# Start-up loads of a fused one-core kernel dealt anew among the issuing engines

## The chip, the cores and the metric

One Trainium2 chip; the kernel runs on one core. The metric is device time in microseconds, the median of three runs. The profile comes from one further execution with the hardware profiler on.

## What is computed

Eight samples of 128 tokens with 128 features pass through four layers, all float32. Cut to what matters:

```python
# layer 0: one of three small networks per sample, chosen by an integer; exact GELU
out_nr  = gelu(x @ w1_nr + b1_nr) @ w2_nr + b2_nr
out_tsr = gelu(x @ w1_tsr + b1_tsr) @ w2_tsr + b2_tsr
out_sr  = gelu(gelu(x @ w1_sr + b1_sr) @ w2_sr + b2_sr) @ w3_sr + b3_sr
x = layernorm(x + pick(itok_B_0_2, out_nr, out_tsr, out_sr)) * gamma + beta
# layer 1: layernorm, normalised over tokens, styled by a subject, then 2 of 8 experts per token
h   = over_tokens(layernorm(x) * ln_g + ln_b)
hyp = relu(subj_emb[itok_B_6_14] @ hyp_w1 + hyp_b1) @ hyp_w2 + hyp_b2
sty = relu(hyp @ sty_w1 + sty_b1) @ sty_w2 + sty_b2
h   = h * (softplus(sty[:, :D]) + 1e-8) + sty[:, D:]
x   = x + sum_over_top2(gate * (relu(h @ exp_w1 + exp_b1) @ exp_w2 + exp_b2))
# layer 2: adapter of width 32, its matrix chosen by an integer (itok_B_0_15), residual, layernorm
# layer 3: rotates pairs of features by the sample's two angles (theta, phi)
```

## The kernel before, in words

The program is written by hand, engine by engine, with semaphores (`wait_ge`). Work is cut by samples: the front (layer 0 and the norms of layer 1) runs in three parts, `FRONT = ((0, 2), (2, 4), (4, 8))`, called part 0, 1 and 2 here. The experts then run as 18 slots of a half or a quarter of the tokens and one expert (`SLOTS`), each of four chunks of the hidden layer; the adapter and the last norm are woven into the last slots.

The order on each engine is the order in which its function is written. What matters here is the start:

- **Loads.** SyncE (L401 to L413) issues `wl0[:, 0:4]` (the first matrices of layer 0), the two loads of L404 (`xf`, the input of part 0 and of part 1, 128 KB each), `cst` (the identity), `xf` of part 2, `rowp` (norm factors, spread over the partitions), and the expert and small weights. ScalarE (L517 to L520) issues `colt` (biases), `wl0[:, 4:9]` and the first 648 columns of `wsm`, the style weights. GpSimd (L462, L463) issues `intb`, the three rows of integers, and `angb`, the angles; both are spread over 128 partitions (`partition_broadcast`). SyncE's loads go through the queue q1 of the profile, ScalarE's through q10, GpSimd's through q0.
- **TensorE** (from L1291) multiplies zeros nine times (`spare_products`, L1185), waits for `wl0[:, 0:4]` and the first `xf`, does four first-layer products of part 0 (`first`, L1131), the second layer (`second`, L1139), then waits for the second `xf` and does two first-layer products of part 1. `branch_parts(0)` (L1149 to L1152) needs `cst`, `xb` and `w2m`, and `style_product(0)` (L1173) needs the style weights and `onehot_s`.
- **VectorE** (from L1009) waits for the integers, and makes out of them the masks `msk` (L699), the biases `l0_b2` (L706 to L708), `xb` (L714), the masked matrices `w2m` (L721) and `onehot_s` (L731). The same for part 1 follows, then the first step of the style and the norm of part 0. `rowp` is first used at L792.
- **ScalarE** applies GELU to the products (L531), loading its function tables in between.
- **GpSimd** has, after its two loads and a memset, only the inverse roots of the norms (L472), then the adds of gated expert outputs into `x2T` (`add_out`, a DMA that adds, L483) and the picks of adapters. The angles are first read at L912, behind the fourth gated output of VectorE's program.

```python
            pe.wait_ge(warm_set, 1)
            spare_products(STYLE_BANK, 9, warm)
            pe.wait_ge(ld_wl0a, 16)
            pe.wait_ge(ld_xf[0], 16)
            for n in range(4):
                first(0, n)
            pe.wait_ge(ld_wl0b, 16)
            second(0)
            pe.wait_ge(ld_xf[1], 16)
            first(1, 0)
            first(1, 1)
            pe.wait_ge(ld_cst, 16)
            branch_parts(0)
            pe.wait_ge(ld_style, 16)
            style_product(0)
```

Of the kernel before, what the change touches and what calls it, by code (L numbers as in the profile page):

```python
# [13 lines left out]
P = 128  # L14
# [63 lines left out]
W_COLS = {}  # L78
# [35 lines left out]
def build(nc, x_feat, cols, ints, angles, w_l0, w_small, rows, w1, w2, consts, out):  # L114
    ctx = ExitStack()
    with ctx:
        def sb(name, shape, dt=F32):
            return ctx.enter_context(nc.sbuf_tensor(name, shape, dt))

        def sem(name):  # L120
            return ctx.enter_context(nc.semaphore(name))
# [13 lines left out]
        wsm = sb("wsm", [P, W_ALL])  # L135
        rowp = sb("rowp", [P, 4, D])
        cst = sb("cst", [P, K_ALL])
        intb = sb("intb", [P, 3, NB], I32)
        angb = sb("angb", [P, 2, NB])
# [130 lines left out]
        def flat(t3, g):  # L270

            return t3[:, gs[g], :].rearrange("p b n -> p (b n)")
# [8 lines left out]
        ld_int = sem("ld_int")  # L281
        ld_col = sem("ld_col")
        ld_ang = sem("ld_ang")
# [3 lines left out]
        ld_style = sem("ld_style")  # L287
# [89 lines left out]
        def cols_of_tokens(lo, hi):  # L377

            return slice(lo * T, hi * T)
# [5 lines left out]
        def expert_of(t3, e):  # L385

            return t3[:, bass.ds(e, 1), :].rearrange("p o n -> p (o n)")

        def chunk(bufs, n):

            _, _, lo, hi, u, at, _ = CHUNKS[n]
            return bufs[u % len(bufs)][:, at:at + (hi - lo) * T]
# [6 lines left out]
        @block.sync  # L399
        def _(sp):  # L400
            sp.dma_start(wl0[:, 0:4, :], w_l0[:, 0:4, :]).then_inc(ld_wl0a, 16)  # L401
            for f in range(2):
                cols_f = cols_of_tokens(*FRONT[f])
                sp.dma_start(xf[:, cols_f], x_feat[:, cols_f]).then_inc(ld_xf[f], 16)  # L404
            at = W_COLS["down"][0]
            sp.dma_start(cst[:], consts).then_inc(ld_cst, 16)
            sp.dma_start(xf[:, half[1]], x_feat[:, half[1]]).then_inc(ld_xf[2], 16)
            sp.dma_start(rowp[:], rows.partition_broadcast(P)).then_inc(ld_rows, 16)
            sp.dma_start(w1raw[:, 0:2, :], w1[:, 0:2, :]).then_inc(ld_first[0], 16)
            sp.dma_start(w2raw[:, 0:2, :], w2[:, 0:2, :]).then_inc(ld_first[1], 16)  # L410
            sp.dma_start(wsm[:, at:], w_small[:, at:]).then_inc(ld_small, 16)
            sp.dma_start(w1raw[:, 2:NE, :], w1[:, 2:NE, :]).then_inc(ld_rest[0], 16)
            sp.dma_start(w2raw[:, 2:NE, :], w2[:, 2:NE, :]).then_inc(ld_rest[1], 16)  # L413

            def store_gates(g):

                sp.wait_ge(combT_ready, g + 1)
                sp.dma_start(gates_all[:, half[g]], flat(combT, g)).then_inc(gates_stored[g], 16)
                sp.wait_ge(gates_stored[g], 16)

            def load_gates(s):

                lo, hi, e = SLOTS[s]
                if s >= NRING:
                    sp.wait_ge(out_gated, s - NRING + 1)
                sp.dma_start(gates[s % NRING][:, 0:(hi - lo) * T],
                             gates_all[e:e + 1, cols_of_tokens(lo, hi)].partition_broadcast(P)
                             ).then_inc(ld_gates[s % NRING], 16)

            def spread_rotation():  # L430

                sp.wait_ge(rot_ready, 1)
                sp.dma_start(rot_all.rearrange("k b d -> b k d"), rot8).then_inc(rot_stored, 16)
                sp.wait_ge(rot_stored, 16)
                sp.dma_start(rot3[:].rearrange("p k b d -> p (k b d)"),
                             rot_all.rearrange("k b d -> (k b d)").partition_broadcast(P)).then_inc(rot_done, 16)

            store_gates(0)
            load_gates(0)
            load_gates(1)  # L440
            load_gates(2)
            sp.wait_ge(x1_ready, 3)
            for s in range(3, FIRST_OF_SECOND):
                load_gates(s)
            store_gates(1)
            for s in range(FIRST_OF_SECOND, NS):
                load_gates(s)
                if s == FIRST_OF_SECOND + 3:
                    spread_rotation()

            sp.wait_ge(res_ready[0], 1)
            sp.dma_start(out[:, gs[0], :], res[:, gs[0], :]).then_inc(stored, 16)
            for i in range(2):
                sp.wait_ge(res_ready[1], i + 1)
                two = slice(G + 2 * i, G + 2 * i + 2)
                sp.dma_start(out[:, two, :], res[:, two, :]).then_inc(stored, 16)
            sp.wait_ge(stored, 16 * 3)

        @block.gpsimd
        def _(pool):  # L460
            V = nc.gpsimd
            pool.dma_start(intb[:], ints.partition_broadcast(P)).then_inc(ld_int, 16)  # L462
            pool.dma_start(angb[:], angles.partition_broadcast(P)).then_inc(ld_ang, 16)  # L463
            V.memset(expo[:], -0.5).then_inc(expo_set, 1)
            pool.wait_ge(expo_set, 1)
            count = [0]

            def inverse_root(n, lo, hi):

                count[0] += 1  # L470
                pool.wait_ge(var_ready, count[0])
                V.tensor_tensor(n.inv[:, lo:hi], n.v[:, lo:hi], expo[:, 0:hi - lo], ALU.pow).then_inc(inv_ready, 1)  # L472

            def add_out(s):

                lo, hi, e = SLOTS[s]
                g = lo // G
                pool.wait_ge(out_gated, s + 1)
                if e == 0:
                    pool.wait_ge(x2T_init, g + 1)  # L480
                else:
                    pool.wait_ge(out_added[g], 16 * e)
                pool.dma_start(x2T[g], gated[s % NRING], accum_op=ALU.add).then_inc(out_added[g], 16)  # L483

            def pick_adapters():

                pool.wait_ge(adapt_in, 1)
                pool.wait_ge(domain_ready, 1)
                for b in range(NB):
                    entry = pool.value_load(domain[0:1, b:b + 1], min_val=0, max_val=ND + 1)  # L490
                    V.tensor_copy(adapt_one[:, b, :], expert_of(adapt_w, entry)).then_inc(adapt_picked, 1)

            inverse_root(n1, 0, 2)
            inverse_root(n2, 0, 2)
            inverse_root(n3, 0, 2)
            inverse_root(n1, 2, 4)
            inverse_root(n2, 2, 4)
            inverse_root(n3, 2, 4)
            inverse_root(n1, 4, 8)
            inverse_root(n2, 4, 8)  # L500
            add_out(0)
            inverse_root(n3, 4, 8)
            for s in range(1, 4):
                add_out(s)
            pick_adapters()
            for s in range(4, LAST_SUMMED):
                if s != LAST_OF_FIRST:
                    add_out(s)
            inverse_root(n4, 0, 4)
            add_out(LAST_SUMMED)  # L510
            inverse_root(n4, 4, 6)
            inverse_root(n4, 6, 8)

        @block.scalar
        def _(act):
            A_ = nc.scalar.activation
            act.dma_start(colt[:], cols).then_inc(ld_col, 16)  # L517
            act.dma_start(wl0[:, 4:9, :], w_l0[:, 4:9, :]).then_inc(ld_wl0b, 16)
            at = W_COLS["down"][0]
            act.dma_start(wsm[:, 0:at], w_small[:, 0:at]).then_inc(ld_style, 16)  # L520

            def bring_in(func):
                A_(table_in[:, 1:2], table_in[:, 0:1], func)
# [62 lines left out]
            def relu(n):  # L586

                s, c, lo, hi, u, _, _ = CHUNKS[n]
                e = SLOTS[s][2]
                src, b = bank[HID_BANKS[n % 4]][:, 0:(hi - lo) * T], bias_w[:, e, c:c + 1]  # L590
                act.wait_ge(hid_mm, n + 1)
                if u >= NHID:
                    if split_unit(u - NHID):
                        act.wait_ge(hid_lo, splits_until(u - NHID))
                    else:
                        act.wait_ge(hid_used, USE_END[u - NHID])
                ins = A_(chunk(hid, n), src, ACT.Relu, bias=b)  # L597
                if split_unit(u):
                    if split_unit(u - NBUF):
                        act.wait_ge(hid_used, USE_END[u - NBUF])  # L600
                    ins = A_(chunk(hidh, n), src, ACT.Relu, bias=b)  # L601
                ins.then_inc(hid_f, 1)
# [856 lines left out]
```

## Time and profile before

| | |
|---|---|
| median of 3 runs (lowest, highest) | 145.27 us (145.03, 145.5) |
| the profiled execution's own time | 145.65 us |
| its span, first to last instruction | 143.8 us |
| mean granted TensorE clock | 0.992 of full speed |
| busy: TensorE products / loads | 135.7 us (94%) / 103.2 us (72%) |
| busy: VectorE, ScalarE, GpSimd | 92.8 (64%), 96.9 (67%), 25.9 (18%) us |
| moved by DMA | 16.30 MB in 7195 packets, mean 113 GB/s |

The busy shares are means over the whole span. Where the change lies, in the first ten microseconds, they say little, and one has to read the timeline and the DMA queues of that stretch. "To landing" of a load is the time from its issue's start to the moment when its semaphore is complete.

### The profile page before, as it was taken

How to read it: one execution, taken by the hardware profiler on the slowest of the kernel's cores; microseconds unless marked ns; L12 is line 12 of the kernel's file. 1: busy time of each engine (PE TensorE's matmuls, PEld its weight loads, DVE VectorE, ACT ScalarE, POOL GpSimd, SP SyncE). 2: the span in 40 equal slices, each digit the busy share in tenths (PEclk: the TensorE clock that was granted, in tenths of full speed). 3: DMA queues.
4: the chain of work that ended last, by engine and by line, in shares of the span. 5: the costliest groups of instructions: out<-in, count | busy, mean ns of one | idle time of the engine just before them, and what ended most of it. 6: DMA issues, size and time to landing. Idle time of an engine off the chain costs nothing.

```text
span 143.8 us, 2169 instructions
## 1 busy us (share of the span) xinstructions
PE 135.7 (94%) x662; PEld 103.2 (72%) x662; DVE 92.8 (64%) x313; ACT 96.9 (67%) x180; POOL 25.9 (18%) x40
## 2 busy tenths in 40 slices
PE   6969999999999999999999999999999999999950
PEld 6857845999988656465667777887888588997540
DVE  0096898965997117379877997592665624934673
ACT  4352799972829906957799999999989763555010
POOL 4001211210023205012255021120220002220110
PEclk9999999999999999999999999999999999999996
DMA  4999950000006800440865347945345103350011
GB/s 112 220 343 440 431 242 5 0 0 0 5 17 250 170 9 0 75 73 0 177 190 93 65 161 289 308 89 106 79 82 97 36 0 67 79 138 15 0 36 36
DMA packets 7195, 16.30 MB, mean 113 GB/s; under 512 B 968, under 2 KB 2176, under 8 KB 6800
## 3 DMA queue, kind: packets, MB, share of 16 engines
q1 hardware_dynamic: 4816, 12.07, 24.1%
q0 software_dynamic: 1936, 3.43, 14.8%
q10 hardware_dynamic: 432, 0.67, 1.3%
q8 instruction: 5, 0.08, 0.2%
q14 instruction: 6, 0.05, 0.1%
HBM read 12.18 MB, written 0.57 MB: 89 GB/s over the span
## 4 chain that ended last, share of the span: by engine, by line
PE 73%; issue 9%; DVE 7%; DMA 5%; POOL 3%; ACT 1%; SPq 1%; DVEq 0%; POOLq 0%; ACTq 0%
PE bank L1268 12%; PE bank L1242 9%; PE bank L1246 8%; PE bank L1243 8%; PE bank L1259 5%; DMA xf<-x_feat 5%; PE bank L1261 5%; PE bank L1260 5%; PE bank L1131 4%; POOL n_inv L472 2%; PE bank L1139 2%; PE bank L1272 2%; PE bank L1280 2%; PE bank L1287 2%; PE bank L1223 1%
## 5 line engine op out<-in xcount | busy, mean ns | idle before, releaser
L597 ACT ACTIVATE w2m<-bank,wsm 128x512 f32<-128x512 f32 (+1 forms) x60 | 35.1, 609 | 10.4 <-PE bank L1246 9.5
L1242 PE MATMUL bank<-hsh,w1h 128*128 128x512 f32 (+1 forms) x80 | 35.0, 438 | 0.3 <-DVE hsh L856 0.3
L1246 PE MATMUL bank<-hsl,w1h 128*128 128x512 f32 (+1 forms) x80 | 28.0, 350 | 0.0
L1243 PE MATMUL bank<-hsh,w1l 128*128 128x512 f32 (+1 forms) x80 | 27.9, 348 | 0.0
L1268 PE MATMUL bank<-w2m,w2raw 128*128 128x256 f32 (+1 forms) x72 | 24.3, 451 | 0.0
L949 DVE TENSOR_TENSOR hidl<-w2m,hidh 128x1024 fp32r<-128x1024 f32 x12 | 14.7, 1224 | 14.3 <-ACT hidh L601 14.3
L601 ACT ACTIVATE hidh<-bank,wsm 128x512 fp32r<-128x512 f32 x32 | 22.2, 693 | 0.0
L472 POOL TENSOR_TENSOR n_inv<-n_v,expo 128x2 f32<-128x2 f32 (+1 forms) x12 | 10.1, 841 | 58.1 <-DVE n_v L780 58.1
L1242 PEld LDWEIGHTS bank<-hsh,w1h 128*128 128x128 f32 x80 | 15.0, 188 | 6.4 <-issue 3.7
L1243 PEld LDWEIGHTS bank<-hsh,w1l 128*128 128x128 f32 x80 | 15.1, 189 | 4.2 <-issue 2.4
L1246 PEld LDWEIGHTS bank<-hsl,w1h 128*128 128x128 f32 x80 | 15.0, 188 | 2.5 <-DVE hsl L858 0.4
L597 ACT ACTIVATE hid_more<-bank,wsm 128x512 f32<-128x512 f32 (+1 forms) x20 | 11.5, 601 | 6.2 <-PE bank L1246 5.5
L1268 PEld LDWEIGHTS bank<-w2m,w2raw 128*128 128x128 f32 x72 | 12.7, 189 | 3.0 <-issue 1.4
L1259 PE MATMUL bank<-hidh,w2h 128*128 128x512 f32 x32 | 12.9, 403 | 0.0
L531 ACT ACTIVATE branch<-bank,colt 128x256 f32<-128x256 f32 (+1 forms) x15 | 7.7, 541 | 7.5 <-PE bank L1131 6.4
L771 DVE BATCH_NORM_STATS2 n_st<-bank 128x6 f32<-128x128 f32 x24 | 5.6, 287 | 11.0 <-PE bank L1195 7.1
L1261 PE MATMUL bank<-hidl,w2h 128*128 128x512 f32 x32 | 12.6, 395 | 0.0
L1260 PE MATMUL bank<-hidh,w2l 128*128 128x512 f32 x32 | 12.5, 391 | 0.0
L483 POOL DMA_DIRECT2D branch<-z x7 | 6.0, 861 | 32.7 <-DVE z L966 28.9
L1131 PE MATMUL bank<-xf,wl 128*128 128x256 f32 (+1 forms) x24 | 8.0, 462 | 1.2 <-DMA xf<-x_feat 1.1
L483 POOL DMA_DIRECT2D branch<-x x6 | 5.2, 859 | 17.9 <-DVE x L966 15.8
L1268 PE MATMUL bank<-hid_more,w2raw 128*128 128x256 f32 (+1 forms) x24 | 8.3, 449 | 0.0
(162 smaller groups left out, 208.6 us busy)
## 6 DMA issues: line engine op xcount, KB each, us to landing
xb<-gates_all SPq DMA_DIRECT2D x7, 256.0 KB, 3.8
cg<-gates_all SPq DMA_DIRECT2D x7, 256.0 KB, 4.1
branch<-z POOLq DMA_DIRECT2D x7, 256.0 KB, 4.5
w1raw<-w SPq DMA_DIRECT2D x1, 1536.0 KB, 11.0
w2raw<-w SPq DMA_DIRECT2D x1, 1536.0 KB, 14.1
branch<-x POOLq DMA_DIRECT2D x6, 256.0 KB, 4.0
rot<-rot_all SPq DMA_DIRECT2D x1, 1536.0 KB, 7.7
w1raw<-w SPq DMA_DIRECT2D x1, 512.0 KB, 8.5
```

Source lines behind the costliest of these rows:

```text
L472: V.tensor_tensor(n.inv[:, lo:hi], n.v[:, lo:hi], expo[:, 0:hi - lo], ALU.pow).then_inc(inv_ready, 1)
L597: ins = A_(chunk(hid, n), src, ACT.Relu, bias=b)
L601: ins = A_(chunk(hidh, n), src, ACT.Relu, bias=b)
L949: V.tensor_tensor(hidl[u % NBUF][:], hid[u % NHID], hidh[u % NBUF][:].bitcast(F32), ALU.subtract).then_inc(hid_lo, 1)
L1131: M(o, wl0[:, n, :], xf[:, cols_of_tokens(*FRONT[f])], start=True, stop=True).then_inc(l0_mm, 1)
L1242: M(o, w1h[w][:, cs], high, start=True, stop=False)
L1243: M(o, w1l[w][:, cs], high, start=False, stop=False)
L1246: M(o, w1h[w][:, cs], low, start=False, stop=True).then_inc(hid_mm, 1)
L1259: M(o, w2h[e % NW][:, cs], chunk(hidh, n), start=first, stop=False)
L1260: M(o, w2l[e % NW][:, cs], chunk(hidh, n), start=False, stop=False)
L1261: M(o, w2h[e % NW][:, cs], chunk(hidl, n), start=False, stop=last).then_inc(hid_used, 1)
L1268: M(o, w2raw[:, e, cs], chunk(hid, n), start=first, stop=last).then_inc(hid_used, 1)
```

## The change

Three loads change their place. The integers go from GpSimd to ScalarE's queue as its third, the style weights from there to SyncE's queue right behind the constants, and the angles from GpSimd to the end of SyncE's loads. GpSimd issues none. Every load keeps its semaphore, its source and its destination, and every wait stays.

```diff
@@ SyncE
             sp.dma_start(cst[:], consts).then_inc(ld_cst, 16)
+            sp.dma_start(wsm[:, 0:at], w_small[:, 0:at]).then_inc(ld_style, 16)
             sp.dma_start(xf[:, half[1]], x_feat[:, half[1]]).then_inc(ld_xf[2], 16)
...
             sp.dma_start(w2raw[:, 2:NE, :], w2[:, 2:NE, :]).then_inc(ld_rest[1], 16)
+            sp.dma_start(angb[:], angles.partition_broadcast(P)).then_inc(ld_ang, 16)
@@ GpSimd
-            pool.dma_start(intb[:], ints.partition_broadcast(P)).then_inc(ld_int, 16)
-            pool.dma_start(angb[:], angles.partition_broadcast(P)).then_inc(ld_ang, 16)
             V.memset(expo[:], -0.5).then_inc(expo_set, 1)
@@ ScalarE
             act.dma_start(wl0[:, 4:9, :], w_l0[:, 4:9, :]).then_inc(ld_wl0b, 16)
-            at = W_COLS["down"][0]
-            act.dma_start(wsm[:, 0:at], w_small[:, 0:at]).then_inc(ld_style, 16)
+            act.dma_start(intb[:], ints.partition_broadcast(P)).then_inc(ld_int, 16)
```

SyncE's program at its start, before (`wl` stands for `wl0`, and a name's digits are left out; the last two numbers are partitions and elements of each):

```order
1 L401 DMA wl<-w_l 128x512
2 L404 DMA xf<-x_feat 128x256 x2
3 L406 DMA cst<-consts 128x136
4 L407 DMA xf<-x_feat 128x512
5 L408 DMA rowp<-rows 128x512
6 L409 DMA w1raw<-w 128x1024
7 L410 DMA w2raw<-w 128x1024
8 L411 DMA wsm<-w_small 128x812
9 L412 DMA w1raw<-w 128x3072
10 L413 DMA w2raw<-w 128x3072
11 L418 DMA gates_all<-xf 8x512 [waits combT_ready]
```

and now:

```order
1 L401 DMA wl<-w_l 128x512
2 L404 DMA xf<-x_feat 128x256 x2
3 L406 DMA cst<-consts 128x136
4 L407 DMA wsm<-w_small 128x648
5 L408 DMA xf<-x_feat 128x512
6 L409 DMA rowp<-rows 128x512
7 L410 DMA w1raw<-w 128x1024
8 L411 DMA w2raw<-w 128x1024
9 L412 DMA wsm<-w_small 128x812
10 L413 DMA w1raw<-w 128x3072
11 L414 DMA w2raw<-w 128x3072
12 L415 DMA angb<-angles 128x16
```

The style weights (128x648) now stand fourth in front of the input of part 2, and the angles close the list.

ScalarE's program at its start, before:

```order
1 L517 DMA colt<-cols 128x17
2 L518 DMA wl<-w_l 128x640
3 L520 DMA wsm<-w_small 128x648
4 L523 ACT_TABLE_LOAD
5 L523 ACTIVATE table_in<-table_in 1x1 [waits warm_set]
6 L531 ACTIVATE branch<-bank,colt 128x256 [waits l0_mm,ld_col]
```

and now:

```order
1 L517 DMA colt<-cols 128x17
2 L518 DMA wl<-w_l 128x640
3 L519 DMA intb<-ints 128x24
4 L522 ACT_TABLE_LOAD
5 L522 ACTIVATE table_in<-table_in 1x1 [waits warm_set]
6 L530 ACTIVATE branch<-bank,colt 128x256 [waits l0_mm,ld_col]
```

The integers (128x24) take the third place, in which the style weights were; nothing else moves on ScalarE, TensorE or VectorE.

## Rows read from the trace of the kernel before

**Rows 1.** Chain of waits, 0 to 45 us: start us, us, what.

```profile
1.65 7.55 DMA xf<-x_feat
```

**Rows 2.** Timeline, TensorE's loads and products: start us, us, engine, line, out<-in [idle before].

```profile
1.09 3.92 PEld L1185 LDWEIGHTS bank<-z 128*128 128x128 f32 x18 [1.09 <-DVE z L694]
5.26 0.73 PEld L1131 LDWEIGHTS bank<-xf,wl 128*128 128x128 f32 x4 [0.25 <-issue]
...
5.29 1.96 PE L1131 MATMUL bank<-xf,wl 128*128 128x256 f32 x8
7.09 1.06 PE L1139 MATMUL bank<-branch,wl 128*128 128x256 f32 x4
9.25 1.13 PE L1131 MATMUL bank<-xf,wl 128*128 128x256 f32 x4 [1.10 <-DMA xf<-x_feat]
...
11.65 0.28 PE L1173 MATMUL bank<-onehot_s,wsm 32*64 32x8 f32 x2
```

**Rows 3.** Busy time by window: stretch, its us, busy of each engine, clock, DMA share, GB/s.

```profile
20.00:40.00 20.00, 19.95 (x129) 16.64 (x128) 16.18 (x84) 15.48 (x36) 2.84 (x5) 1.00 0.02 7
```

**Rows 4.** DMA issues (queue, count, KB, median us to landing), and L404's two landings.

```profile
wsm<-w_small ACTq DMA_DIRECT2D x1, 324.0 KB, 7.7
wl<-w_l ACTq DMA_DIRECT2D x1, 320.0 KB, 4.2
...
rowp<-rows SPq DMA_DIRECT2D x1, 256.0 KB, 7.6
...
intb<-ints POOLq DMA_DIRECT2D x1, 12.0 KB, 5.5
...
DMA to landing us min/median/max: 4.0/5.8/7.6
```

**Rows 5.** Busy time by window, the same columns.

```profile
4.50:5.00 0.50, 0.50 (x4) 0.50 (x3) 0.00 (x0) 0.00 (x0) 0.00 (x0) 1.00 1.61 120
5.00:5.50 0.50, 0.43 (x3) 0.25 (x3) 0.00 (x0) 0.00 (x0) 0.00 (x0) 1.00 0.48 6
...
10.00:11.00 1.00, 1.00 (x10) 0.97 (x9) 1.00 (x5) 0.89 (x2) 0.00 (x0) 1.00 1.05 428
```

**Rows 6.** DMA queues in 4 to 6, 6 to 9, 2 to 3, 48 to 52 us: packets, MB, share.

```profile
q0 software_dynamic: 26, 0.01, 58.8%
...
q0 software_dynamic: 38, 0.01, 22.3%
...
q10 hardware_dynamic: 119, 0.01, 8.6%
...
q0 software_dynamic: 144, 0.26, 36.3%
```

**Rows 7.** Timeline, issues of SyncE, GpSimd and ScalarE.

```profile
1.18 0.89 SPq L404 DMA_DIRECT2D xf<-x_feat  x2
...
3.08 0.43 SPq L408 DMA_DIRECT2D rowp<-rows  x1
...
1.30 0.73 POOL L462 DMA_DIRECT2D intb<-ints  x1 [0.85 <-POOLq L1453]
...
1.17 0.46 ACTq L518 DMA_DIRECT2D wl<-w_l  x1
1.66 0.45 ACTq L520 DMA_DIRECT2D wsm<-w_small  x1
```

**Rows 8.** Timeline, VectorE, from the integers on.

```profile
6.81 0.32 DVE L699 TENSOR_SCALAR msk<-intb 128x8 f32<-128x8 int32 x3 [5.77 <-DMA intb<-ints]
...
9.86 0.22 DVE L731 TENSOR_SCALAR onehot_s<-sid,colt 32x8 f32<-32x8 f32 x1
```

**Rows 9.** Timeline, VectorE, the first use of rowp.

```profile
13.63 0.60 DVE L792 SCALAR_TENSOR_TENSOR cg<-bank,n_mv,rowp 128x128 f32<-128x128 f32 x2
```

**Rows 10.** Timeline, GpSimd, the first add and the root behind it.

```profile
46.78 0.95 POOL L483 DMA_DIRECT2D branch<-z  x1 [1.18 <-DVE z L966]
55.21 1.03 POOL L472 TENSOR_TENSOR n_inv<-n_v,expo 128x4 f32<-128x4 f32 x1 [7.48 <-DVE n_v L780]
```

## The prediction

> **What bounds the kernel now.** I read the chain of waits first, from its start. It runs through one load: the second quarter of the input, `xf` tokens 256 to 511 (the second pass of L404, called xf1 here), is what TensorE waits for, 7.55 us from 1.65 to 9.20 [rows 1]. TensorE's own timeline shows the size of the hole: the four passes of the second layer start at 7.09, and the next pass, on xf1, starts at 9.25 [rows 2]. Each of those passes follows the one before it by (7.09-5.29)/8 = 0.225 us, so TensorE would be ready for xf1 at 7.09 + 4 x 0.225 = 7.99. The hole is 9.25 - 7.99 = **1.26 us**. After it TensorE is never idle for long; 19.95 us of the 20 us from 20 to 40 are busy [rows 3], so whatever moves the start of this work moves the end.
>
> Then: why is xf1 late? The two loads of L404 are of equal size and are issued one right behind the other, yet take 4.0 and 7.6 us [rows 4, 7]. The windows by half microsecond show the DMA engines busy from 4.50 to 5.00 while 120 GB/s move, and 6 GB/s from 5.00 to 5.50, against 428 GB/s at 10 to 11 us [rows 5]. The queues by window say who holds them. In 4 to 6 us the software queue q0, which only GpSimd's two loads use here, has 26 packets and 58.8% of 16 engines' time: 0.588 x 2 x 16 = 18.8 us, or **1.18 us on each engine** for the integers' 12 KB. In 6 to 9 us its 38 packets take 0.223 x 3 = 0.67 us on each engine, for the angles' 8 KB. The last two rows of the group give the contrast: on ScalarE's queue q10, 119 packets, nearly all the 68-byte rows of `colt`, take 0.086 x 16 / 119 = 12 ns each, and q0 itself at 48 to 52 us takes 0.363 x 64 / 144 = 161 ns for each packet of GpSimd's later adding transfers [rows 6]. So two tiny transfers stop all sixteen engines, and the other queues with them, for about 1.85 us in total, just while xf1 is next in line.
>
> **The change, part by part.** GpSimd issues nothing at the start; the integers come third on ScalarE's queue, where the style weights were; the style weights stand behind the constants on SyncE's; the angles last on SyncE's.
>
> (1) The hold on the engines goes. xf1 then follows xf0 on q1. xf0 lands at 1.18 + 4.0 = 5.2 [rows 4, 7]; 128 KB at 428 GB/s are 0.3 us, doubled for ScalarE's packets in between, so xf1 lands near 5.8. If one full hold of 1.18 us came along with the integers, it would be 7.0. Both are ahead of 7.99. I take the full **-1.26 us**; the lower bound is 0 (xf1 stays where it is), and more than 1.26 isn't to be had here.
>
> (2) xf0 may land a little sooner too, as the hold is in the window from 4 us on and xf0 lands at 5.2. The warm-up products are ahead of its first pass: their last weight load ends at 1.09 + 3.92 = 5.01, and the first real load starts at 5.26, so between 0 and 0.25 us are there [rows 2]. I take **-0.15**, nearer to the row, for the spare products' last pass still drains.
>
> (3) The integers. VectorE waits for them to 6.81, then makes masks, biases, `xb`, `w2m` and `onehot_s`, the last done at 9.86 + 0.22 = 10.08, that is 3.27 us after they land [rows 8]. TensorE's first use of `onehot_s` is at 11.65, and would be at 11.65 - 1.41 = 10.24 [rows 2]. So they may land as late as 10.24 - 3.27 = 6.97 at no cost. Third on q10 they follow `wl0` 4 to 8, which lands at 1.17 + 4.2 = 5.4 [rows 4, 7] with the hold and somewhat sooner without. 128 packets of 96 bytes at 12 ns, 8 to an engine, are 0.1 us. I take a landing near 5.5 and a cost of 0. At 5.5 VectorE is 1.3 us ahead of before and only its wait for TensorE grows.
>
> (4) The style weights move from a landing of 1.66 + 7.7 = 9.4 [rows 4, 7] to the place behind `cst`. Ahead of their end on q1 stand 256 + 128 + 128 + 68 + 324 KB, on q10 at most 340 KB: from xf1's landing at 5.8 at most 392 KB are left, 0.9 us at 428 GB/s, so near 6.7. They are wanted with `onehot_s` at 10.24. Cost 0. If q1 held them for 1.85 us more it would still be 0.
>
> (5) The half of the input for tokens 512 to 1023, `rowp` and the expert weights get 324 KB more ahead of them on q1, but q10 carries 324 KB less beside it. The one wanted soonest after its landing is `rowp`: landed at 3.08 + 7.6 = 10.7, wanted at 13.63, or at 12.2 when all moves up [rows 4, 7, 9]. Cost 0 even if it doesn't move at all.
>
> (6) One issue more ahead on SyncE (0.43 us for `rowp`'s) is hidden, as the issues run far ahead of the landings: `rowp` is issued at 3.08 and lands at 10.7 [rows 7]. The angles are read only behind the fourth gated output, tens of microseconds on: 0.
>
> (7) GpSimd's first software transfer is now the first add, 46.78 in the trace. The integers were issued at 1.30 and landed at 6.8; if part of that is the price of a first use, the add now pays it. Behind the add GpSimd has nothing ready until the root at 55.21, 7.5 us after the issue ends [rows 10]. Cost 0; that cover would have to be gone before it is 1 to 2 us.
>
> **Sum.** -1.26 - 0.15 = -1.41 us. The profiled execution took 145.65 us (its span 143.8 and 1.85 around it), so it would take 144.24. The median of the runs shown is 0.38 lower, 145.27, and gives 145.27 - 1.41 = 143.86: **143.9 us**.
>
> **The rivals.**
>
> *A, small replicated reads are slow on any queue.* The 1.18 us then come from 96-byte reads of one place, 147 ns each, and not from GpSimd's queue. For it: both transfers that held the engines are such reads, and q0's later packets of 2 KB take 161 ns, not 1.2 us. Against: the 68-byte packets on q10 took 12 ns [rows 6], though these are not one place read 128 times. The integers would start behind `wl0` near 5.0 and take 1.18 us, twice that with SyncE's packets between: 7.4. xf1 is still there in time, `onehot_s` is 7.4 - 6.97 = 0.4 late: 144.3 us. The Trainium skill ("DMA: Bandwidth & Descriptors", Specifications) puts the least size for full rate at 512 B, with a read-modify-write below it; that speaks for A, and by it alone the angles' small rows would be slow too, but after everything else. The 12 ns row does not bear it out for 68 bytes.
>
> *B, it is the bytes.* All queues feed the same 16 engines, xf1 comes when its share of the bytes has moved, and who issued them only changes who spends the issue time. Then xf1 stays at 9.2, as does the hole, and the time at 145.2 to 145.3. The window with 6 GB/s while loads are queued speaks against it [rows 5]. It is what the Trainium skill says ("DMA: Bandwidth & Descriptors", Issuing engines are not separate DMA queues): transfers run on the same engines whichever engine started them, and spreading the issues saves only sequencer time. By that sentence this change gives nothing, by rows 6 it gives the hole.
>
> *C, slower: the third place on ScalarE's queue is a late one.* The style weights in that place landed at 9.4. If it was the place, and the integers land at 9.4 as well, 2.6 us later than now, `onehot_s` is there at 9.4 + 3.27 = 12.6 where 11.65 is met now: +1.0, 146.3 us. It decides from a landing at 11.65 - 3.27 = 8.4 on. For it is only that one landing; against it, that transfer had 27 times the bytes and both holds to sit through.
>
> That the change doesn't do what it says is excluded by the order: the integers are third on ScalarE, the weights behind `cst`, and GpSimd has no load.
>
> **How the numbers follow.** My forecast has 0.70, A 0.14, B 0.10, C 0.04, and 0.02 are for something else that is slower. The 0.3% that a measurement of this kernel can tell from no change are 0.44 us, a time of 144.83 or less. The forecast and A are faster: 0.84; B is no change: 0.10; C and the rest slower: 0.06. The range reaches down to the full 1.26 + 0.25 and some 0.3 of scatter (three runs lie within 0.47), 143.4, and up over A with its neighbours, 144.8; it leaves out B and C.
>
> **What would show it.** Right: no wait of TensorE for `xf`, the second `xf` load down from 7.6 to some 4 to 5 us, q0 absent before 40 us, L1139 and the next first-layer pass back to back near 8, `msk` starting near 5.5, and from 20 us on the same timeline 1.4 us earlier. A: `msk` starts at 7 or later and TensorE waits at the first style product. B: xf1 still at 9. Wrong altogether: the head is 1.4 us shorter and the end is not, which would mean that something with its own date, which I haven't seen, stands between.

## The result and the profile after

Median 144.51 us of 22 runs (144.16 to 145.12), against 145.28 us of 22 runs of the kernel before (144.35 to 146.1): a ratio of 0.9942, 95% interval 0.9928 to 0.9956. The change is faster by 0.77 us (0.6%). The forecast was 143.9 (143.4 to 144.8); of the 1.41 us that its sum promised, little more than half came. Ratios here and below leave out the executions that lie more than 1.5% above the fastest of their kernel: six of the twelve of e9, one of the kernel before beside e1 to e4, and none elsewhere.

The chain of waits of the changed kernel starts like this (start us, us, what):

```profile
1.09 4.21 PE bank L1184 x18
5.30 2.73 PE bank L1130 x8
8.03 0.90 PE bank L1138 x4
8.92 0.86 PE bank L1130 x4
```

The wait for `xf` [rows 1] is gone; from 1.09 on the chain is TensorE alone. So the hole is closed, as forecast. But look at the second line: the eight first-layer passes of part 0 take 2.73 us in the chain and 2.83 in the timeline, where the timeline of before had 1.96 [rows 2]. The loads of TensorE's weights show how the passes follow each other (start, us, engine, line, count):

```profile
5.17 2.46 PEld L1130 LDWEIGHTS bank<-xf,wl 128*128 128x128 f32 x8 [0.17 <-issue]
7.79 0.73 PEld L1138 LDWEIGHTS bank<-branch,wl 128*128 128x128 f32 x4 [0.17 <-issue]
8.54 0.62 PEld L1130 LDWEIGHTS bank<-xf,wl 128*128 128x128 f32 x3
```

and the windows count them on both sides of 6.95 us (stretch, its us, busy of each engine with the instructions that started, clock, DMA share, GB/s):

```profile
5.15:6.95 1.80, 1.80 (x5) 1.51 (x5) 0.31 (x3) 0.46 (x1) 0.00 (x0) 1.00 0.68 214
6.95:7.75 0.80, 0.80 (x5) 0.57 (x3) 0.69 (x4) 0.56 (x3) 0.00 (x0) 1.00 1.06 403
```

Five loads start in 1.80 us and then three in the first part of 0.80. The spacing of these passes is 0.43 us before 6.95 and 0.22 after it, as the two clock levels of 1.2 and 2.4 GHz would have it; before the change all eight start 0.22 us apart from 5.26 on:

```profile
5.26 1.59 PEld L1131 LDWEIGHTS bank<-xf,wl 128*128 128x128 f32 x8 [0.25 <-issue]
```

The column of the granted clock reads 1.00 on both sides of the step, so here one has to read the spacing. The trace bears it out: its first entry for the granted clock, full speed, stands at 6.95 us in the changed kernel and at 5.00 in the kernel before, and the column reads 1.00 where there is no entry yet. In both kernels TensorE had done nothing but the nine products of zeros, without a pause from 1.09 to 5.0 us, and then paused for 0.25 us (before) and 0.17 us (after). In this execution the slow passes cost 2.46 - 1.59 = **0.87 us** of the head's gain: the load for the pass on the second `xf` starts at 8.54 and not near the 7.84 of the forecast.

The loads landed as follows (queue, count, KB, us to landing), with the two of L404 in the second piece:

```profile
wsm<-w_small SPq DMA_DIRECT2D x1, 324.0 KB, 5.2
wl<-w_l ACTq DMA_DIRECT2D x1, 320.0 KB, 4.0
...
rowp<-rows SPq DMA_DIRECT2D x1, 256.0 KB, 5.8
...
intb<-ints ACTq DMA_DIRECT2D x1, 12.0 KB, 5.0
angb<-angles SPq DMA_DIRECT2D x1, 8.0 KB, 13.7
```

```profile
DMA to landing us min/median/max: 3.9/4.3/4.7
```

The second `xf` lands at 1.6 + 4.7 = 6.3 and not at 9.2; the style weights at 2.59 + 5.2 = 7.8; `rowp` at 3.54 + 5.8 = 9.3, where 13.03 is when it is wanted; the angles at 6.95 + 13.7 = 20.7. The integers landed at 1.66 + 5.0 = 6.6, not at the 5.5 that was forecast, and just inside the 6.97 up to which they cost nothing. The windows show a dip:

```profile
4.50:5.00 0.50, 0.50 (x4) 0.50 (x3) 0.00 (x0) 0.00 (x0) 0.00 (x0) 1.00 0.90 275
5.00:5.50 0.50, 0.50 (x3) 0.34 (x2) 0.00 (x0) 0.00 (x0) 0.00 (x0) 1.00 0.49 82
5.50:6.00 0.50, 0.50 (x2) 0.41 (x2) 0.00 (x0) 0.00 (x0) 0.00 (x0) 1.00 0.45 97
```

In 5 to 6 us the engines move 82 and 97 GB/s though the style weights and more are queued. GpSimd's queue is not in it. From 5.0 to 5.5 us the queues are (packets, MB, share):

```profile
q1 hardware_dynamic: 51, 0.04, 43.7%
q10 hardware_dynamic: 42, 0.00, 5.3%
```

ScalarE's 42 packets there, which are nearly all the integers', show 5.3% of the time. So a dip like that of [rows 5] has outlived the software queue, and this time the integers' own packets do not show it. Those of the style weights behind them do: the thirteen that start in 5 to 6 us take 0.30 us each in the mean, and the 112 of the same size in the same microsecond of e4 (below) take 0.11.

### The profile page after: what moved, and what is told of

It reads as the page before. It is cut to its first block, busy times and chain, and to the rows that moved or that the text cites. A ratio compares the mean times of both kernels' runs of the same rounds, so it can differ in the third digit from the quotient of the medians.

```text
span 143.2 us, 2169 instructions
## 1 busy us (share of the span) xinstructions
PE 136.3 (95%) x662; PEld 104.0 (73%) x662; DVE 92.6 (65%) x313; ACT 97.1 (68%) x180; POOL 25.9 (18%) x38
## 4 chain that ended last, share of the span: by engine, by line
PE 78%; issue 9%; DVE 7%; POOL 3%; ACT 1%; DVEq 0%; POOLq 0%; ACTq 0%
PE bank L1267 12%; PE bank L1241 9%; PE bank L1245 8%; PE bank L1242 8%; PE bank L1130 6%; PE bank L1258 6%; PE bank L1260 5%; PE bank L1259 5%; PE bank L1184 3%; PE bank L1138 3%; POOL n_inv L472 2%; PE bank L1271 2%; PE bank L1279 2%; PE bank L1286 2%; PE bank L1222 1%
## 5 line engine op out<-in xcount | busy, mean ns | idle before, releaser
L472 POOL TENSOR_TENSOR n_inv<-n_v,expo 128x2 f32<-128x2 f32 (+1 forms) x12 | 10.1, 841 | 59.4 <-DVE n_v L779 59.4
L1130 PE MATMUL bank<-xf,wl 128*128 128x256 f32 (+1 forms) x24 | 8.8, 499 | 0.0
```

The costliest lines, as they stand in the source:

```text
L1130: M(o, wl0[:, n, :], xf[:, cols_of_tokens(*FRONT[f])], start=True, stop=True).then_inc(l0_mm, 1)
```

## The experiments

Two things were open: what holds the engines (the software queue, **S**, or that 128 partitions read one place of a few bytes, **P**, which is rival A's mechanism), and where the rest of the 1.41 us stayed (**C**, the late step to quick passes, which the hole before had covered). All ratios are to the kernel before, run on the same chip in the same batch; its median was 145.78 us beside e1 to e4, 145.26 beside e5 to e7, 145.81 beside e8 and e9, and 145.42 beside e12. A ratio is not exactly the quotient of two medians, and it is the ratio that is read here.

**e1, the integers' move without the angles'.** The change, and:

```diff
@@ SyncE
-            sp.dma_start(angb[:], angles.partition_broadcast(P)).then_inc(ld_ang, 16)
@@ GpSimd
+            pool.dma_start(angb[:], angles.partition_broadcast(P)).then_inc(ld_ang, 16)
```

> The change, but the angles stay on GpSimd. In the traces the software queue held the engines 1.18 us for the integers and 0.67 us for the angles; the part for the integers is gone here. Theory S (the software queue is what holds them): the angles are now its first transfer, one hold of 0.7 to 1.2 us stays and falls on the second xf load, which lands 0.7 to 1.2 us later than the 6.3 us of the change, so at 7.0 to 7.5, still ahead of TensorE's need; time within 0.3 us of the change (144.5). Theory P (reads of a few bytes at one place by 128 partitions are slow on any queue): the integers' own hold near 5 to 6 us stays and the angles' comes on top; xf later than 7.5 and onehot_s later; 144.8 to 145.2.

Measured: 145.5 us, ratio 1.0003 (0.9982 to 1.0025). By the ratio both theories had it faster than it is. `xf` came as S said (1.6 + 5.8 = 7.4; P had it later than 7.5), and TensorE used it at once, but the integers came late, as only P had it. VectorE, and then TensorE:

```profile
7.66 0.32 DVE L698 TENSOR_SCALAR msk<-intb 128x8 f32<-128x8 int32 x3 [6.63 <-DMA intb<-ints]
...
10.71 0.22 DVE L730 TENSOR_SCALAR onehot_s<-sid,colt 32x8 f32<-32x8 f32 x1
```

```profile
7.97 1.03 PE L1130 MATMUL bank<-xf,wl 128*128 128x256 f32 x4
9.39 0.46 PE L1148 MATMUL bank<-cst,xb 128*128 128x128 f32 x2 [0.40 <-issue]
...
11.12 0.28 PE L1172 MATMUL bank<-onehot_s,wsm 32*64 32x8 f32 x2
...
11.87 0.38 PE L1130 MATMUL bank<-xf,wl 128*128 128x256 f32 x1
```

The integers land at 7.66, 0.7 after the 6.97 of the prediction's part (3). TensorE has issued the passes on the second `xf` by 8.6, has to wait for `xb` (made until 9.28) to 9.4, and it is at `onehot_s` at 11.12, where it would have been at 10.26 (e7, below, whose pass on the second `xf` starts at the same 7.75). So 0.86 us of what the earlier `xf` gave is handed back here. This is rival A's price, paid because the angles stand in the integers' way.

**e2, the angles' move alone.** The kernel before, and:

```diff
@@ SyncE
+            sp.dma_start(angb[:], angles.partition_broadcast(P)).then_inc(ld_ang, 16)
@@ GpSimd
-            pool.dma_start(angb[:], angles.partition_broadcast(P)).then_inc(ld_ang, 16)
```

> The kernel before, with only the angles moved to the end of SyncE's loads. Theory S: the integers' hold of 1.18 us in 4 to 6 us stays, the second one of 0.67 us is gone, so the second xf load lands at 9.2 less 0.7 to 1.5, that is 7.7 to 8.5; the hole of 1.26 us shrinks to 0 to 0.5: 144.5 to 145.0. If all of the gain comes from the integers: 145.3.

Measured: 144.9 us, ratio 0.9942 (0.9922 to 0.9962), the same as the whole change. The second `xf` lands at 1.6 + 6.3 = 7.9, as S had it (this run does not part S from P), the integers at 6.93, inside their 6.97. So by these ratios one half of the change gives all of it, and the other half nothing that can be told from none.

**e3, the kernel before with rows of their own.** Nothing moves; the host lays the integers and the angles out once for each of the 128 partitions, and each partition reads its own 96 or 64 bytes:

```diff
-            pool.dma_start(intb[:], ints.partition_broadcast(P)).then_inc(ld_int, 16)
-            pool.dma_start(angb[:], angles.partition_broadcast(P)).then_inc(ld_ang, 16)
+            pool.dma_start(intb[:], ints).then_inc(ld_int, 16)
+            pool.dma_start(angb[:], angles).then_inc(ld_ang, 16)
```

> The kernel before, still on GpSimd's queue, but the integers and the angles lie in DRAM once for each partition (the host lays them out so), so that 128 partitions read 128 places. Theory S (the queue): the holds stay, xf lands near 9.2, 145.3. Theory P (one place read 128 times): the holds shrink to well under 0.3 us for each engine, the second xf lands at 5.5 to 6.5 and the time is that of the change or below, 144.0 to 144.5.

Measured: 144.84 us, ratio 0.9947 (0.9925 to 0.9969). The same loads from the same queue, in 4 to 6 us (packets, MB, share of 16 engines):

```profile
q0 software_dynamic: 37, 0.01, 4.7%
```

4.7% where it was 58.8% [rows 6]; the integers land at 5.7. In both traces the integers are 16 packets of 768 bytes, eight rows in each; they take 1.17 us each in the kernel before and 0.08 here. So neither the queue nor the number or size of the packets differs, only where they read. The second `xf` lands at 1.6 + 5.6 = 7.2, later than the 5.5 to 6.5 of P, but in time for TensorE at 7.77; ScalarE's style weights still go beside it, which may be why. P holds and S falls.

**e4, the change with rows of their own.** The same edit of the two loads and of the layout, on the changed kernel.

> The change, with the integers and angles laid out once for each partition. In the trace of the change the engines move only 82 and 97 GB/s in 5.0 to 5.5 and 5.5 to 6.0 us, although loads are queued, and the integers land at 6.6 and not at 5.5. Theory P: that dip goes, integers land at 5.5 or sooner, the expert weights come 0.7 to 1 us sooner; the time stays within 0.2 us of the change, as nothing waits for them. Theory S, or a dip of another origin: dip and landing stay.

Measured: 144.5 us, ratio 0.9922 (0.9891 to 0.9953), which does not part it from the change. The dip is gone:

```profile
5.00:5.50 0.50, 0.50 (x3) 0.43 (x3) 0.00 (x0) 0.00 (x0) 0.00 (x0) 1.00 0.88 325
5.50:6.00 0.50, 0.50 (x3) 0.39 (x2) 0.17 (x3) 0.00 (x0) 0.00 (x0) 1.00 0.97 380
```

325 and 380 GB/s where 82 and 97 were; the integers land at 5.83 (5.5 was expected), the second `xf` at 5.6. The hold was on the hardware queue as well. One part of the expectation missed: the expert weights did not come 0.7 to 1 us sooner. The first of them lands at 4.0 + 7.2 = 11.2, and in the change at 4.0 + 6.9 = 10.9, as e4 has a dip of its own later on:

```profile
7.00:7.50 0.50, 0.50 (x4) 0.43 (x3) 0.50 (x3) 0.46 (x2) 0.00 (x0) 1.00 0.85 147
7.50:8.00 0.50, 0.50 (x4) 0.34 (x3) 0.50 (x2) 0.50 (x3) 0.00 (x0) 1.00 0.93 197
```

What moves there is `rowp` (the later half of the 256 packets of 2 KB), which is also one place read by 128 partitions. Its 128 packets take 0.18 us each in the mean here and 0.14 in e3, against 0.08 in the kernel before and in e8 and 0.10 in the change. Why it is slow in some kernels and not in others no run settles; nothing waited for it.

**e8, e1 with rows of their own for the angles.** In the kernel of e1 GpSimd's load becomes `pool.dma_start(angb[:], angles)`; the integers are still read at one place.

> The integers third on ScalarE's queue and the style weights behind the constants, the angles on GpSimd, as in e1, but the angles laid out in DRAM once for each partition. e1 gave nothing (1.0003): its integers landed at 7.7 and TensorE's third product of the second part came at 11.8 and not 10.9. Theory P (128 partitions that read one place of 64 or 96 bytes hold the engines, on any queue): the angles' hold goes, the integers land at 6.5 to 6.9, and the time is that of the change, a ratio of 0.994 to 0.996. Theory Q (any small transfer on GpSimd's queue does it): it stays at 1.000.

Measured: 144.58 us, ratio 0.9926 (0.9901 to 0.995). GpSimd issues a load at the start, and nothing is lost by it; its queue in 4 to 6 us:

```profile
q0 software_dynamic: 32, 0.01, 1.8%
```

Q (any small transfer on GpSimd's queue does it) falls, P holds once more. The integers land at 6.94.

**e5 and e6, both kernels without the products of zeros.** They feed no output.

```diff
-            spare_products(STYLE_BANK, 9, warm)
```

> The kernel before without the nine products of zeros (which feed no output). Theory C (the part of the gain that is missing went to passes at the low one of TensorE's two clock levels, which the hole before had hidden): the first real passes, at 5.3 us, then run at 0.43 us each and not at 0.22 in every execution; twelve of them stand ahead of the hole, which has room for 1.26 us, so TensorE is at the pass on the second xf at some 10 to 10.5 and not 9.25, and the passes behind it are partly slow too: 146.3 to 147.5, 1.0 to 2.2 more than before. Rival N (the clock has nothing to do with it): no change beyond 0.1 us.

> The change without the nine products of zeros. Theory C: the same slow passes with no hole to hide them, so the gap to the kernel before without them narrows from 0.8 us to 0 to 0.4 us, and this one stands 1.5 to 2.7 us above the change. Rival N: 144.5.

Measured: 146.37 us, ratio 1.0067 (1.0039 to 1.0095), and 146.57 us, ratio 1.0071 (1.0034 to 1.0108). First of the kernel before, then of the change, TensorE's loads:

```profile
5.37 3.06 PEld L1131 LDWEIGHTS bank<-xf,wl 128*128 128x128 f32 x8 [5.37 <-issue]
8.52 1.62 PEld L1139 LDWEIGHTS bank<-branch,wl 128*128 128x128 f32 x4
10.22 0.75 PEld L1131 LDWEIGHTS bank<-xf,wl 128*128 128x128 f32 x2
```

```profile
5.40 3.06 PEld L1130 LDWEIGHTS bank<-xf,wl 128*128 128x128 f32 x8 [5.40 <-issue]
8.55 1.57 PEld L1138 LDWEIGHTS bank<-branch,wl 128*128 128x128 f32 x4
10.14 0.84 PEld L1130 LDWEIGHTS bank<-xf,wl 128*128 128x128 f32 x4
```

All eight passes are 0.43 us apart, and TensorE gets to the second `xf` at 10.2 and 10.1, after it has landed in either (9.3 and 6.3). There is no hole in either kernel, and no difference between them is seen, though by their intervals one of half a microsecond could hide: the change is worth something only as long as TensorE arrives before the input. N (the clock has nothing to do with it) falls.

**e7, the change once more.** No edit.

> The change once more, unedited. In its profile TensorE's passes of 256 columns follow each other by 0.43 us until 6.9 us and by 0.22 from then on; in the profile before the step stands at 5.0. Theory C: the moment of the step is not fixed by the program and differs from execution to execution; here it can stand elsewhere, and each microsecond by which it comes sooner than 6.9 (down to 5.2) takes 0.5 us off TensorE's pass on the second xf, which stood at 8.76, and off the span (143.2). Rival N: the step is at 6.9 again, the span at 143.2.

Measured: 144.6 us, ratio 0.9955 (0.9939 to 0.9971). Its profiled execution took 144.33 us:

```profile
5.24 1.59 PEld L1130 LDWEIGHTS bank<-xf,wl 128*128 128x128 f32 x8 [0.59 <-issue]
6.99 0.73 PEld L1138 LDWEIGHTS bank<-branch,wl 128*128 128x128 f32 x4 [0.17 <-issue]
7.75 0.84 PEld L1130 LDWEIGHTS bank<-xf,wl 128*128 128x128 f32 x4
```

The same program; here the eight loads take 1.59 us and not 2.46, the pass on the second `xf` starts at 7.75, and the span is 142.5. Against the profile before that is 1.3 us less, which is the 1.41 of the forecast but for 0.1. The step falls among the products of zeros this time (their 18 loads take 3.56 us and not 3.91), and the trace's first entry for the clock stands at 4.21. C holds for the change.

**e10 and e11, the kernel before twice more.** No edit.

> The kernel before, unedited, for its profile. Theory C: the moment when TensorE's passes go from 0.43 to 0.22 us differs from execution to execution (5.0 us in the first profile), but the hole of 1.26 us ahead of the pass on the second xf takes it up: that pass stands at 9.25 and the span is 143.8 within 0.2 us wherever the step falls. Rival: the span moves with the step as it did in the change (142.5 with the step at 4.2, 143.2 with it at 6.9).

> The same once more, as the step may fall early in the first of the two. Theory C: span 143.8 within 0.2 us, pass on the second xf at 9.25. Rival: 142.5 to 143.2 or 143.8 to 144.5, by the step.

Measured: 145.2 and 144.78 us, spans 143.4 and 143.0. Of e10, and then of e11:

```profile
5.70 1.85 PEld L1131 LDWEIGHTS bank<-xf,wl 128*128 128x128 f32 x8 [0.70 <-issue]
7.71 0.73 PEld L1139 LDWEIGHTS bank<-branch,wl 128*128 128x128 f32 x4 [0.17 <-issue]
8.79 0.30 PEld L1131 LDWEIGHTS bank<-xf,wl 128*128 128x128 f32 x2 [0.35 <-DMA xf<-x_feat]
```

```profile
5.33 1.59 PEld L1131 LDWEIGHTS bank<-xf,wl 128*128 128x128 f32 x8 [0.33 <-issue]
7.09 0.73 PEld L1139 LDWEIGHTS bank<-branch,wl 128*128 128x128 f32 x4 [0.17 <-issue]
8.18 0.73 PEld L1131 LDWEIGHTS bank<-xf,wl 128*128 128x128 f32 x4 [0.36 <-DMA xf<-x_feat]
```

Here C as I had put it misses: the span isn't 143.8 each time. The rival misses too, for the span does not follow the step: the trace's first entry for the clock stands at 5.00, 6.25 and 5.30 us, the span is 143.8, 143.4 and 143.0. What moves it is the landing of the second `xf`. The landings of the two loads in e10, and then in e11:

```profile
DMA to landing us min/median/max: 4.4/5.8/7.1
```

```profile
DMA to landing us min/median/max: 4.0/5.3/6.5
```

So the second `xf` lands at 1.6 + 7.1 = 8.7 and 1.6 + 6.5 = 8.1, where it was 9.2, and in all three TensorE waits for it. The hole that it leaves is small: 8.79 - (7.71 + 4 x 0.22) = 0.2 us in e10, where TensorE comes late too, as its first `xf` lands only at 5.6 and some passes are slow, and 0.2 in e11. The 1.26 us of the first profile were a long hole.

Across the profiles (e9 and e12 follow below) one rule carries: the span is the start of the load for the pass on the second `xf` (T) plus 134.7 us. It fails by 1 us in e1, where the integers come late, and by 0.3 in e5, where passes behind T are slow too.

| kernel | T, us | span, us | span - T |
|---|---|---|---|
| before | 9.25 | 143.84 | 134.6 |
| e10, before again | 8.79 | 143.4 | 134.6 |
| e11, before again | 8.18 | 143.0 | 134.8 |
| the change | 8.54 | 143.2 | 134.7 |
| e7, the change again | 7.75 | 142.5 | 134.8 |
| e2 | 8.66 | 143.3 | 134.6 |
| e3 | 7.77 | 142.5 | 134.7 |
| e4 | 8.38 | 143.1 | 134.7 |
| e8 | 7.89 | 142.7 | 134.8 |
| e9 | 7.21 | 141.9 | 134.7 |
| e12 | 7.68 | 142.4 | 134.7 |
| e6, the change without zeros | 10.14 | 144.8 | 134.7 |
| e5, before without zeros | 10.22 | 145.2 | 135.0 |
| e1 (late integers) | 7.75 | 143.4 | 135.7 |

**e9, the first input earlier.** e4, with the first `xf` first on ScalarE's queue, and six products of zeros:

```diff
@@ SyncE, behind wl0[:, 0:4]
-            for f in range(2):
-                cols_f = cols_of_tokens(*FRONT[f])
-                sp.dma_start(xf[:, cols_f], x_feat[:, cols_f]).then_inc(ld_xf[f], 16)
+            cols_f = cols_of_tokens(*FRONT[1])
+            sp.dma_start(wl0[:, 4:9, :], w_l0[:, 4:9, :]).then_inc(ld_wl0b, 16)
+            sp.dma_start(xf[:, cols_f], x_feat[:, cols_f]).then_inc(ld_xf[1], 16)
@@ ScalarE
+            cols_f = cols_of_tokens(*FRONT[0])
+            act.dma_start(xf[:, cols_f], x_feat[:, cols_f]).then_inc(ld_xf[0], 16)
             act.dma_start(colt[:], cols).then_inc(ld_col, 16)
-            act.dma_start(wl0[:, 4:9, :], w_l0[:, 4:9, :]).then_inc(ld_wl0b, 16)
@@ TensorE
-            spare_products(STYLE_BANK, 9, warm)
+            spare_products(STYLE_BANK, 6, warm)
```

> e4 (rows of their own for integers and angles) with the first part's input first on ScalarE's queue, ahead of the biases, the second matrices of layer 0 behind the first on SyncE's, and six products of zeros in place of nine (they feed no output). wl0 and the first xf are 384 KB, which at the 200 to 300 GB/s of 2 to 3.5 us land near 3.8, and not at 5.1. Theory C (what counts is TensorE's start and the level of its clock): real passes start near 3.8 to 4.0, 1.1 to 1.3 us sooner; where the clock has risen by then the whole comes through, where it rises at 6.9 half of it; median ratio 0.985 to 0.990. Rival: the integers and biases bound the next steps and less than 0.3 us comes through, 0.992.

Measured: 145.85 us, 143.69 to 146.74, ratio 0.9986 (0.9951 to 1.0021). The profiled execution is the quickest of all, and half of the twelve are slower than the 145.81 us of the kernel before in that batch. TensorE pauses ahead of its first real pass:

```profile
1.09 2.63 PEld L1185 LDWEIGHTS bank<-z 128*128 128x128 f32 x12 [1.09 <-DVE z L694]
4.58 1.59 PEld L1131 LDWEIGHTS bank<-xf,wl 128*128 128x128 f32 x8 [0.85 <-DMA wl<-w_l]
```

**e12, the same with eight products of zeros.**

```diff
-            spare_products(STYLE_BANK, 6, warm)
+            spare_products(STYLE_BANK, 8, warm)
```

> e9 with eight products of zeros in place of six. e9's times lay from 143.7 to 146.7 with a median no better than before, though in its profile the span is the shortest so far (141.9, the step to the quick passes at 3.9 us); there TensorE stood idle for 0.6 us between the last product of zeros, at 4.0, and the first real one, at 4.6. Theory G (that pause lets the quick level come late in most executions, and the slow ones are those): with the pause filled the real passes start at 4.6 to 4.7, the spread narrows to some 1 to 1.5 us and the median ratio is 0.987 to 0.991. Rival (the early input itself is what hurts, by the order of the loads): the spread and the ratio of e9 stay, 0.995 to 1.002.

Measured: 144.22 us, 143.75 to 145.11, ratio 0.993 (0.9901 to 0.9959). The pause is filled:

```profile
1.09 3.49 PEld L1185 LDWEIGHTS bank<-z 128*128 128x128 f32 x16 [1.09 <-DVE z L694]
4.58 2.18 PEld L1131 LDWEIGHTS bank<-xf,wl 128*128 128x128 f32 x8
```

The times now lie within 1.4 us and not 3, and the ratio fell by 0.0056, some 0.8 us, in the direction that theory G wanted (the pause lets the quick level come late), though e12 ran on another chip than e9. G's ratio of 0.987 to 0.991 was not met; in this profile the eight loads take 2.18 us and not 1.59. That the slow executions of e9 were those with a late step is argued, not shown, as only a quick one of them was profiled. By their intervals e12 and e4 can't be parted from the change, so no version here is shown to beat it.

## Why the prediction came out as it did

**The hole, part (1).** The mechanism was right in its course: small transfers held the sixteen engines, `xf` got free of them (6.3, forecast 5.8, bound 7.0), the wait went. Two things in it were not. The holder is not the software queue but the reading of one place by 128 partitions, as rival A had it (e3, e4, e8); the change works since the angles no longer stand ahead of `xf` (e2), and the integers' own hold went with them to the other queue. And the term of -1.26 us was mis-sized: it was one execution's hole. In the three profiles of the kernel before T is 9.25, 8.79 and 8.18, 8.74 in the mean; in the two of the change 8.54 and 7.75, 8.15 in the mean; that is 0.6 us, beside the 0.77 between the medians. The sum saw a sign of it and passed it by: it took the hole of an execution of 145.65 us off a median of 145.27, though by the rule of the table a quicker execution of the kernel before has a smaller hole.

That the time lies in the range is in part luck. The range reached up to 144.8 for the sake of A, whose 144.3 is nearer to the 144.51 than the forecast's 143.9, and the gain came by the place of the angles and not by the queue that the prediction blamed.

**What was missing from the sum.** The prediction took TensorE's pace as given, 0.225 us for a pass. With the hole in place a late step to that pace costs nothing until the hole is used up; without it each microsecond of slow passes costs half a microsecond of the end. In the first profile of the change that took 0.87 us, in e7 nothing. At the medians it weighs less than the size of the hole. An estimate by the rule of the table: a profiled execution takes 1.8 us more than its span, so T is the time less 136.5 us, which gives 8.8 for the median of 145.28 and 8.0 for that of 144.51. The forecast had 9.25 and 7.84. Of the missing 0.64 us, some 0.5 are then a hole that was smaller than in the first profile, and some 0.15 are left for the slow passes. I had the spacing of the spare products and that of the real ones in the same timeline and did not ask what separates them.

**TensorE's start, part (2).** Forecast -0.15; it started at 5.17 (before: 5.26), in e7 at 5.24. Next to nothing: the first `xf` lands 3.9 us after its issue where it took 4.0 [rows 4]. Of the kernels with nine products of zeros only e4 started sooner, at 4.90.

**Integers, part (3).** Forecast at 5.5 with a cost of 0; they came at 6.6, cost 0. The limit of 6.97 was the useful number: 6.93 in e2 was free, 7.66 in e1 cost the whole gain. It was a little high, as it left out the 0.19 us from the end of `onehot_s` (10.93 in e1) to its use (11.12), and it moves with T: e1's own figures give 7.66 - 0.86 = 6.80 for a T of 7.75, and at e2's T of 8.66 later integers would have been free as well.

**Parts (4) to (7).** All covers held. Style weights 7.8 (forecast 6.7, wanted at 11.05), `rowp` 9.3, the angles at 20.7 (read at 68.1), and GpSimd's root behind the first add still came after 7.4 us of waiting.

**The rivals.** A was right on the cause and wrong on the price: the integers are held, by 0.8 us (6.64 against 5.83 in e4), but that is less than the slack they have. The Trainium skill's limit of 512 B for full rate ("DMA: Bandwidth & Descriptors", Specifications) is not what held the engines: rows of 96 and 64 bytes, far below it, took 4.7% of the engines' time in place of 58.8% once each partition had a place of its own (e3). B's outcome did not come, yet its sentence stands: by the same page of the Trainium skill (Issuing engines are not separate DMA queues) the issuing engine changes only the time for issuing, and in e3 and e8, where GpSimd issues, the ratio is that of the change. C did not come; the third place on ScalarE's queue was no late one.

## What to carry to other kernels

A tiny load spread over all partitions from one place is not free: here it held the DMA engines for about a microsecond on either kind of queue, so either lay it out once for each partition on the host or issue it behind everything that the start needs. Before a hole at the start is counted as gain, look at what else it hides, and take its size from several executions. When loads are dealt anew, work out for each the latest landing that costs nothing; here that one number decided between a ratio of 0.994 and one of 1.000.

## What the runs showed of the hardware

- 128 reads of one 96-byte place: 1.18 us on each engine on the software queue [rows 6], and 0.08 with a place for each partition, in packets of the same number and size. On the hardware queue the packets read 5.3% busy, but the engines together fell to 82 GB/s for half a microsecond; with a place for each partition, 325 GB/s.
- The landing of one load differs between executions of one program: 9.2, 8.7 and 8.1 us for the second `xf` of the kernel before.
- TensorE's step from passes 0.43 us apart to 0.22 falls at another moment in each execution of one program (5.00, 6.25 and 5.30 us in the kernel before; 6.95 and 4.21 in the change, by the first entry for the clock in each trace), after the same nine products of zeros from 1.09 us on; the eight first loads took 1.59, 1.85 and 1.59, and 2.46 and 1.59 us. The granted-clock column read 1.00 on both sides. Without those products the eight passes took 3.06 us, all at the slow level.
